# A vision tower on one core: filter runs loaded in two pieces instead of six, and the last moves spread over three DMA queues

## The edit

Each order's filter runs are read by one load of 120 partitions, with a source of three groups of 40, instead of three loads of 40 partitions. Of the nine moves of the last two pairs, ScalarE's queue issues three each, GpSimd's three, and SyncE's three; before, SyncE issued six and five, GpSimd three and four. The waits follow the new counts.

```diff
         def strips(queue, i):
             queue.wait_ge(filt_saved, 16 * 3)
-            for g in range(GROUPS):
-                src = bass.AP(scratch.tensor, (i * (D + 1) + g * DG + 1) * PITCH - (POS - SEQ), [[1, POS], [1, STRIP]])
-                queue.dma_start(strip[i][g * POS:(g + 1) * POS, :], src).then_inc(toep_in[i], 16)
+            src = bass.AP(scratch.tensor, (i * (D + 1) + 1) * PITCH - (POS - SEQ),
+                          [[DG * PITCH, GROUPS], [1, POS], [1, STRIP]])
+            queue.dma_start(strip[i], src).then_inc(toep_in[i], 16)
...
-        POOL_PARTS = {len(PAIRS) - 3: 3, len(PAIRS) - 2: 3, len(PAIRS) - 1: 4}
+        POOL_PARTS = {len(PAIRS) - 3: 3, len(PAIRS) - 2: 3, len(PAIRS) - 1: 3}
+        ACT_PARTS = {len(PAIRS) - 2: 3, len(PAIRS) - 1: 3}
+        SP_PARTS = {p: len(PARTS) - POOL_PARTS.get(p, 0) - ACT_PARTS.get(p, 0) for p in range(len(PAIRS))}
...
-                move(sp, p, PARTS[:len(PARTS) - POOL_PARTS.get(p, 0)], moved[p % 4])
+                move(sp, p, PARTS[:SP_PARTS[p]], moved[p % 4])
...
-                act.wait_ge(toep_in[i], 16 * GROUPS)
+                act.wait_ge(toep_in[i], 16)
...
+            for p, n in ACT_PARTS.items():
+                move(act, p, PARTS[SP_PARTS[p]:SP_PARTS[p] + n], moved_act)
...
-                pe.wait_ge(moved[k], 16 * sum(len(PARTS) - POOL_PARTS.get(p, 0) for p in range(k, len(PAIRS), 4)))
+                pe.wait_ge(moved[k], 16 * sum(SP_PARTS[p] for p in range(k, len(PAIRS), 4)))
             pe.wait_ge(moved_pool, 16 * sum(POOL_PARTS.values()))
+            pe.wait_ge(moved_act, 16 * sum(ACT_PARTS.values()))
```

More of the change, by code:

```diff
@@ L185, in build @@
         moved_pool = sem("moved_pool")
+        moved_act = sem("moved_act")
         env_exp = sem("env_exp")
```

## The computation

```python
h = tok(x)                                     # (64, 37, 192)
u = layernorm(h)
z = short_conv(u @ W_lin.T + b_lin)            # 3 taps, 3*192 channels
xs, v = z[:, :2 * d], z[:, 2 * d:] + u
f = h_param * (exp(alphas * t) + win_b)        # the filters, (2, 192, L)
f = f / sum(abs(f), channels)
for i in range(2):
    v = v + softmax(xs[i], channels) * (fft_conv(f[i], v) + v * Bmat[i])
h = h + v + v @ W_out.T + b_out
h = h + tree_ffn(layernorm(h))                 # 21 nodes, a path of 11
```

## The kernel as it stood

| what | value |
|---|---|
| median of three runs | 253.82 us |
| profiled execution, time / span | 255.03 / 253.1 us |
| TensorE busy (matmul) | 220.2 us, 87% |
| VectorE, ScalarE, GpSimd busy | 155.1, 90.2, 57.5 us |
| mean granted TensorE clock | 0.946 |
| tiles waited for in the chain of waits (`xbuf<-in_xT`) | 11% of the span |
| SyncE's issuing of moves in that chain (L303) | 7% of the span |
| filter runs (`toep<-filter_rows`, `X<-filter_rows`) | 6 loads of 793.8 KB |

### Profiler output for the unedited kernel

How to read it: one execution, slowest core, us unless ns; L and a number is a source line. 1 busy time by engine, 2 the same in 40 slices (tenths; PEclk the granted TensorE clock), 3 DMA queues, 4 the chain that set the end, 5 groups by cost and what they waited for, 6 DMA issues and landing times.

```text
span 253.1 us, 3557 instructions
## 1 busy us (share of the span) xinstructions
PE 220.2 (87%) x1190; PEld 170.3 (67%) x1190; DVE 155.1 (61%) x426; ACT 90.2 (36%) x252; POOL 57.5 (23%) x82
## 2 busy tenths in 40 slices
PE   6799899379999999979876976999998999989565
PEld 3699586248767767525444435999987899868454
DVE  4258365433757777658699500667775877885933
ACT  2000232412776963653464200000006766823510
POOL 8120201000235226324444500000000221130900
PEclk9999999977999999997997798899999999999958
DMA  6977768766252512212223431000000000000415
GB/s 193 339 221 205 190 204 170 178 224 166 62 147 77 169 51 65 75 35 74 75 78 106 123 94 41 0 3 0 1 3 0 0 3 0 0 3 1 123 52 147
DMA packets 15568, 23.40 MB, mean 92 GB/s; under 512 B 2662, under 2 KB 11850, under 8 KB 15310
## 3 DMA queue, kind: packets, MB, share of 16 engines
q1 hardware_dynamic: 12942, 17.21, 22.8%
q10 hardware_dynamic: 2016, 5.16, 7.7%
q0 software_dynamic: 592, 0.81, 1.3%
HBM read 14.93 MB, written 2.15 MB: 68 GB/s over the span
## 4 chain that ended last, share of the span: by engine, by line
PE 58%; DMA 14%; DVE 9%; SPq 8%; ACT 5%; issue 3%; POOL 2%; ACTq 0%; POOLq 0%
PE bank L901 13%; PE bank L795 13%; DMA xbuf<-in_xT 11%; PE bank L826 10%; SPq L303 7%; PE bank L924 3%; DVE toep L552 3%; PE bank L925 3%; PE bank L916 3%; PE bank L961 2%; PE bank L840 2%; PE bank L936 2%; PE bank L935 2%; PE bank L807 2%; DMA X<-stage 2%
## 5 line engine op out<-in xcount | busy, mean ns | idle before, releaser
L795 PE MATMUL bank<-wproj_sb,xbuf 128*120 128x192 f32 x264 | 49.7, 343 | 7.7 <-DMA xbuf<-in_xT 6.3
L795 PEld LDWEIGHTS bank<-wproj_sb,xbuf 128*120 128x120 f32 x264 | 45.3, 192 | 12.1 <-DMA xbuf<-in_xT 7.5
L511 ACT COPY xbuf<-bank 64x120 f32<-64x120 f32 x66 | 16.6, 253 | 55.2 <-PE bank L916 54.0
L587 DVE SCALAR_TENSOR_TENSOR zc<-bank,convw_sb,zc 128x432 f32<-128x432 f32 (+3 forms) x30 | 18.8, 627 | 27.2 <-ACT zc L451 27.0
L901 PE MATMUL bank<-X,toep 120*120 120x128 f32 (+1 forms) x256 | 33.4, 296 | 2.0 <-DMA X<-xbuf 2.0
L901 PEld LDWEIGHTS bank<-X,toep 120*120 120x120 f32 x256 | 32.6, 192 | 3.5 <-DMA X<-xbuf 2.9
L451 ACT ACTIVATE zc<-bank,convw_sb 128x444 f32<-128x444 f32 (+3 forms) x30 | 20.6, 698 | 38.3 <-PE bank L826 38.1
L408 POOL TENSOR_SCALAR stage<-stage,rsum 120x192 f32<-120x192 f32 x24 | 18.1, 766 | 51.1 <-DVE rsum L604 51.1
L826 PE MATMUL bank<-uTA,wlinA_sb 128*128 128x444 f32 (+3 forms) x60 | 28.1, 550 | 0.7 <-ACT uTB L434 0.7
L389 POOL TENSOR_SCALAR vareps<-mv 120x4 f32<-120x4 f32 (+1 forms) x12 | 2.9, 244 | 106.8 <-DVE mv L568 106.8
L826 PE MATMUL bank<-uTB,wlinB_sb 128*128 128x444 f32 (+3 forms) x60 | 26.2, 518 | 0.0
(11 more groups left out here) (86 smaller groups left out, 335.5 us busy)
## 6 DMA issues: line engine op xcount, KB each, us to landing
xbuf<-in_xT ACTq DMA_DIRECT2D x14, 360.0 KB, 3.4
X<-stage SPq DMA_DIRECT2D x66, 60.0 KB
xbuf<-in_xT SPq DMA_DIRECT2D x8, 360.0 KB, 3.9
toep<-filter_rows SPq DMA_DIRECT2D x3, 793.8 KB
X<-filter_rows SPq DMA_DIRECT2D x3, 793.8 KB
out_rows<-h SPq DMA_DIRECT2D x11, 180.0 KB, 2.1
X<-xbuf SPq DMA_DIRECT2D x23, 60.0 KB
wproj_sb<-in_wproj SPq DMA_DIRECT2D x2, 288.0 KB, 4.7
```

The source lines that it names most:

```text
L511: nc.scalar.copy(dst.rearrange("p (j l) -> p j l", j=TILE_IMAGES), src[:, g]).then_inc(vT_copied, 1)
L587: nc.vector.scalar_tensor_tensor(dst[:, :, 1:SEQ], src[:, :, 0:SEQ - 1], convw_sb[0:m, c, 1:2], dst[:, :, 1:SEQ], ALU.mult, ALU.add).then_ ...
L795: ins = mm(tok_bank(t)[0:ROWS, 0:D], xbuf[:, t % BATCH, c * ROWS:(c + 1) * ROWS], wproj_sb[:, c, :], start=(c == 0), stop=(c == KCH - 1))
```

## A guess before measuring

The prediction took the chain of waits to run through the filter loads (TensorE waiting for tiles queued behind them) and the last moves before the convolution: 253.8 - 5.7 - 3.1 = 245.0 us, range 241.0 to 250.5 us.

## Timing with the edit

New time over old: 1.098, so slower.

The kernel became slower: 279.8 us against 254.2 us in the same comparison, a ratio of 1.098 (95% interval 1.091 to 1.105). The profiled execution took 279.13 us, its span is 276.4 us, and the mean granted TensorE clock fell from 0.946 to 0.92.

A forecast was written before the change was run, and what follows sets the result against it.

The forecast's parts named there:

- a load of 40 rows had looked like ten: Filter runs: about 10 of 16 engines busy from 48 us on, so a load of 40 rows was read as using ten.
- The rival: Filter loads: 3 x 40 rows spread over fewer engines, three at worst; tiles some 10 us later, about 260 us; slower 0.07.
- The 5.7 us for a shorter wait for tiles: Filter runs: with 15 engines most of TensorE's 6.0 us wait for image tiles goes, say 5 to 6; 5.7 in the sum.
- the runs' 290 us of engine time: Runs' queue, 26 to 60 us: 0.534 x 34 us x 16; over 15 engines 19 us, runs done near 47 us.
- about 3.1 us: Last moves: five fewer on SyncE end its issues 4.05 us sooner; convolution starts at most 3.4 us earlier, 3.1 in the sum.

## Review

### Why the prediction was wrong on the loads and right on the moves

**The main cause: the source's first dimension, 3, put each load on three engines.** The prediction took a load of 120 rows for one that 15 engines carry, because a load of 40 rows had looked like ten; it looked at the count of rows, not at how the source lists them (3 groups of 40). With the two loads of 3 x 40 rows, three rows were under way at once for most of the time, where it had been nine or ten. The queue with the runs kept 2.7 engines busy on average between 26 and 60 us instead of 8.5, the second run landed at 102.6 us, where it had been in at 61.1 us before, and the kernel took 279.8 us instead of 254.2. With the same number of loads, rows and bytes, but the source written as one uniform list of 120 rows (the second and third groups' filters left out), mostly 14 or 15 rows were under way at once, the runs were in at 56.8 us, and the kernel took 250.6 us. Only the loads did it: with them alone the kernel took 284.28 us, with the moves alone 251.82 us.

This could have been read beforehand: the Trainium skill, page "DMA: Bandwidth & Descriptors", section "Why a DMA increments its semaphore by 16 and not by 1", says that a DMA gets the largest number of engines up to 16 that divides the slowest dimension (other than 1) of both its sides. By that rule 3 and 120 give 3 engines, 40 and 40 give 10, 120 and 120 give 15; the rows under way at once in these traces agree with it: they reach 3, 10 and 15, and stand above that for no more than 0.7 us in each.

**The rival was named, but under-priced.** The prediction did name three engines as its strongest way to a slower end, with a chance of 0.07, and put it near 260 us through image tiles landing some 10 us later. The kernel took 279.8 us, and the tiles were the small part of it. Those issued between 26 and 60 us landed after 19.8 us, as before (19.7). Over the whole span the median landing of ScalarE's 14 tile loads did rise by 10 us, from 3.4 to 13.5, but between 24 and 130 us TensorE waited 9.8 us for tiles instead of 6.0, only 3.8 us more, where the convolution started 25.0 us later. What was not priced is that both runs stand one behind the other in SyncE's queue, and that ScalarE, which cuts the matrices in its program order, stood 36.2 us in line for them. Nor is it ScalarE's stand alone: with the cuts put one step later the kernel still took 276.53 us, since the first moves are in the same queue behind the runs and landed only at 104.2 us, with waits of 18.1 us on ScalarE and 15.7 us on VectorE for them.

**The 5.7 us for a shorter wait for tiles did not come with 15 engines either.** The prediction divided the runs' 290 us of engine time by 15, as if each engine kept its speed, to have them in near 47 us, and took it that TensorE's wait for tiles would go with them. Both steps failed. With the uniform list the queue took 0.659 x 34 x 16 = 358 us of engine time for the same 4.88 MB, 1.49 us for a row instead of 1.21, so that the runs came in 27.7 us from the first row to the last, where six loads of 40 rows had taken 33.7; the prediction had read 29 us before the change, ending near 56 us where the last row ended at 61.1, and reckoned with 19 after it. And though the last row was in 5.3 us sooner than before, TensorE waited 7.6 us for tiles instead of 6.0, and the kernel took 250.6 us, within the noise what it took with the moves alone. That list lies in a shorter stretch of DRAM, so it is no clean measure. With the runs read as pieces of 32 and 8 rows from the true places a row took 1.95 us, tiles landed after 28.5 us, and the kernel took 262.88 us. So in neither way did more engines for the runs cure the wait for tiles. What limits the bytes, the DRAM side or the partitions' side, stays open; it wasn't tried.

**The moves were right in size, but not by the way that was reckoned.** Forecast were about 3.1 us, all of it from an earlier start of the convolution; with the moves alone changed the ratio was 0.989, 2.9 us. Counted from TensorE's first filler matmul, SyncE issued the last move 3.2 us sooner (after 10.4 us instead of 13.6), but that move took 3.42 us to land instead of 2.14, which the prediction had left as it was; so the convolution started 15.8 - 13.9 = 1.9 us sooner. Another 1.4 us came from the convolution itself, 32.0 instead of 33.4 us, which the prediction did not have: that the sum came out is in part luck. Before, TensorE had stood idle 1.4 and 2.0 us just ahead of it, and the granted clock in its first 4 us was 0.66 of full speed, part of the time 1.2 GHz instead of 2.4; with 0.2 and 1.7 us of idling it was 1.00. It goes with the idling and not with the moves as such: in the kernel with the runs read as pieces of 32 and 8 rows, which has the new moves too, TensorE stood idle 1.25 and 2.05 us, the clock in the first 4 us was 0.64, and the convolution took 33.4 us.

### What to carry to other kernels

When loads are merged, read how many engines they will keep busy from the first dimension of both sides of the access pattern, not from the count of partitions: two loads merged by a leading 3 took 74.7 us here, and the six separate loads 33.7. A load that becomes slower also holds everything behind it in its queue, so price it by when the whole queue is through, and by the in-order engine that consumes it, not by the first wait that one sees. And do not divide engine time by more engines without a row that shows them keeping their speed in company.

### What the runs showed of the hardware that was not expected

- In these four kernels, the more engines carried the 20 KB rows at once, the slower was each. Bytes of the runs' queue over its engine time, 26 to 60 us (share x 34 us x 16): 2.17 MB / 90.8 us = 23.9 GB/s for an engine with 3 x 40 rows, 4.88 / 290 = 16.8 with 40 rows, 4.88 / 358 = 13.6 with the uniform 120, and 4.39 / 430 = 10.2 with pieces of 32 and 8. These shares include small other transfers and the time in which tiles share the engines, and the last two kernels also differ in where the rows lie or how they are cut.
- With a long run in the queue and some moves already behind it, SyncE's issue of one move, 0.78 us as a rule, took 5.3 to 6.8 us (with the cuts one step later).
